# A two-layer field-interaction kernel: the second tile's products as 64x64 pieces, shared PSUM banks, and corner squares on GpSimd

### What does this kernel compute?

```python
# inputs (512, 32, 32), W0 (32*32, 128), W1 (32*128, 128), all float32
x, res = inputs, []
for W in (W0, W1):
    prev = x.shape[1]
    z = jnp.einsum('bhd,bmd->bhmd', inputs, x).reshape(b, n * prev, k)
    x = jnp.einsum('bpd,pj->bjd', z, W)
    res.append(x)
out = jnp.sum(jnp.concatenate(res, axis=1), axis=-1)     # (512, 256)
```

### Which lines change?

The second tile's products, 16 of 128 rows by 64 columns with 64 moving columns per round, become 32 of 64x64 with 32 moving columns. Second and narrow tile share PSUM banks (`side_ps`, two buffers of two banks; the narrow tile had one buffer), and the round's order becomes first, narrow, second. ScalarE copies the first tile in one activation and copies the narrow tile before the second. The corner squares move from VectorE to GpSimd. Half of the gram loads are issued by ScalarE. The staged products are cut into other parts for the loop's branches, and the order of batches in x changes with the new tiles.

```diff
-PARTS = (0, 3, 6, 9, 12, 15, 18, 22, STAGED)
+PARTS = (0, 0, 0, 4, 8, 12, 16, 21, STAGED)
...
-        t2_ps = [ctx.enter_context(nc.psum_tensor(f"t2_ps{k}", [P, 512], F32)) for k in range(2)]
-        te_ps = ctx.enter_context(nc.psum_tensor("te_ps", [P, 2, 512], F32))
+        side_ps = [ctx.enter_context(nc.psum_tensor(f"side_ps{k}", [P, 2, 512], F32)) for k in range(2)]
+        T2_COLS, TE_COLS = slice(0, 256), slice(256, 512)
...
-                for side in range(2):
-                    load_gram(0, side, slice(0, 128), range(0, 2))
...
+                for rows, slots, source in gram_pieces(0):
+                    sp.dma_start(gram[rows, 0, slots.start:slots.stop, :].rearrange("p k b -> p (k b)"), source)\
+                        .then_inc(gram_loaded, 16)
...
-                    pool.wait_ge(te_done, o - RING + 1)
+                    pool.wait_ge(t2_done, o - RING + 1)
...
+            def square_corners(o):
+                if o % PART_OCTS == 0:
+                    pool.wait_ge(x_loaded[o // PART_OCTS], 16)
+                if o >= 2:
+                    pool.wait_ge(te_done, o - 1)
+                corners = x[:, o * OCT:(o + 1) * OCT, :].rearrange("p g (n i) -> p g i n", i=4)[:, :, 0:4:3, :]
+                pool.tensor_tensor(xe[o % 2][:, :, FIELDS:X_COLS].rearrange("p g (c n) -> p g c n", c=2),
+                                   corners, corners, ALU.mult).then_inc(corners_made, 1)
...
-                corners = xs.rearrange("p (g n i) -> p g i n", g=OCT, i=4)[:, :, 0:4:3, :]
-                if o >= 2:
-                    dve.wait_ge(te_done, o - 1)
-                dve.tensor_tensor(xe[r][:, :, FIELDS:X_COLS].rearrange("p g (c n) -> p g c n", c=2),
-                                  corners, corners, ALU.mult).then_inc(products_made, 1)
...
-                for c in range(2):
-                    target = t1[:, :, c * SIDE_B + at:c * SIDE_B + at + QUAD_B].rearrange("p h (r b) -> p r h b", r=2)
-                    source = t1_ps[o % 2][:, :, c * 256:(c + 1) * 256].rearrange("p r (b h) -> p r h b", h=FIELDS)
-                    last = act.activation(target, source, ACT.Copy)
-                last.then_inc(t1_free, 1)
+                act.activation(t1[:, :, at:at + OCT_B].rearrange("p h (r b) -> p r h b", r=2),
+                               t1_ps[o % 2][:, :, :].rearrange("p r (b h) -> p r h b", h=FIELDS), ACT.Copy).then_inc(t1_free, 1)
...
                 copy_t1(o)
+                copy_te(o)
                 copy_t2(o)
-                copy_te(o)
...
-                for g in range(OCT):
-                    side, i = divmod(g, QUAD)
-                    batches = t2_ps[r][:, :].rearrange("p (c q i n) -> p c q i n", c=2, q=2, i=QUAD)[:, side, :, i, :]
-                    pe.matmul(batches[0:64], z2[r][:, g, 0:64], xb[k][:, :, g, HALF:FIELDS],
-                              start=True, stop=True, tile_position=(0, 0))
-                    last = pe.matmul(batches[64:128], z2[r][:, g, 64:128], xb[k][:, :, g, 0:HALF],
-                                     start=True, stop=True, tile_position=(0, 64))
-                last.then_inc(t2_done, 1)
...
+            def second_tile(k):
+                r = k % 2
+                cells = [side_ps[r][:, row, T2_COLS] for row in range(2)]
+                for g in range(OCT):
+                    for row in range(2):
+                        rows = slice(row * 64, row * 64 + 64)
+                        for col, others in enumerate((slice(HALF, FIELDS), slice(0, HALF))):
+                            pairs = slice(col * 64, col * 64 + 64)
+                            last = pe.matmul(cells[row][pairs, g * 32:(g + 1) * 32], z2[r][rows, g, pairs],
+                                             xb[k][rows, 2 * row:2 * row + 2, g, others],
+                                             start=True, stop=True, tile_position=(row * 64, col * 64))
+                last.then_inc(t2_done, 1)
...
-                                second_tile(k, chunk)
-                                narrow_tile(k, frees)
+                                narrow_tile(k, rounds, frees, emptied)
+                                second_tile(k)
```

More of the change, by code:

```diff
@@ L26 @@
 QUAD_B = QUAD * GROUP_B
+OCT_B = OCT * GROUP_B
 EXTRA = FIELDS // 2
@@ L44, with k61_kernel @@
 ROW_B = QUAD_B // 2
-PARTS = (0, 3, 6, 9, 12, 15, 18, 22, STAGED)
-def k50_kernel(nc, x_dims, w0_turned, w0_rows, w1, out):
+ROW_SETS = SIDE_B // ROW_B
+PARTS = (0, 0, 0, 4, 8, 12, 16, 21, STAGED)
+def k61_kernel(nc, x_dims, w0_turned, w0_rows, w1, out):
     with ExitStack() as ctx:
@@ L91, in k50_kernel @@
         t1_ps = [ctx.enter_context(nc.psum_tensor(f"t1_ps{k}", [P, 2, 512], F32)) for k in range(2)]
-        t2_ps = [ctx.enter_context(nc.psum_tensor(f"t2_ps{k}", [P, 512], F32)) for k in range(2)]
-        te_ps = ctx.enter_context(nc.psum_tensor("te_ps", [P, 2, 512], F32))
[L94 to L100, removed]
+        side_ps = [ctx.enter_context(nc.psum_tensor(f"side_ps{k}", [P, 2, 512], F32)) for k in range(2)]
+        t1_banks = [[t1_ps[k][:, row, :] for row in range(2)] for k in range(2)]
+        side_banks = [[side_ps[k][:, row, :] for row in range(2)] for k in range(2)]
+        T2_COLS, TE_COLS = slice(0, 256), slice(256, 512)
+        acc_ps = side_banks[1][1]
+        cube_ps = [acc_ps, side_banks[0][0]]
+        staged_ps = side_banks[1] + t1_banks[0] + side_banks[0] + t1_banks[1]
+        T1_SLOTS, SIDE_SLOTS = ((2, 3), (6, 7)), ((4, 5), (0, 1))
+        natural_ps = t1_banks[0] + side_banks[0] + t1_banks[1] + [side_banks[1][0]]
         d_row1 = nc.dram_tensor("d_row1", (P, FIELDS, J), F32, kind="Internal").ap()
@@ L139, in k50_kernel @@
         products_made = sem("products_made")
+        corners_made = sem("corners_made")
         t1_done = sem("t1_done")
@@ L160, in k50_kernel, with gram_pieces @@
         LATER = (CHUNK_OCTS, CHUNK_OCTS + 1)
+        def gram_pieces(side):
+            own = d_te[:, 0:FIELDS, :, :].rearrange("c (q m) h b -> q c m (h b)", q=BLOCKS)
+            for q, rows, slots in ((0, slice(0, 128), range(0, 2)), (1, slice(0, 96), range(2, 4)),
+                                   (3, slice(96, 128), range(2, 4)), (2, slice(0, 128), range(4, 5))):
+                width = len(slots) * SIDE_B
+                yield rows, slots, own[q, side, :, q * EIGHT * SIDE_B:].rearrange("m (g n) -> m g n", n=width)
         block = ctx.enter_context(nc.Block())
@@ L281, in store_te @@
                     .then_inc(te_slots_loaded, 16)
[L282 to L288, removed]
-                for side in range(2):
-                    load_gram(0, side, slice(0, 128), range(0, 2))
-                    load_gram(1, side, slice(0, 96), range(2, 4))
-                    load_gram(3, side, slice(96, 128), range(2, 4))
-                    load_gram(2, side, slice(0, 128), range(4, 5))
+                for rows, slots, source in gram_pieces(0):
+                    sp.dma_start(gram[rows, 0, slots.start:slots.stop, :].rearrange("p k b -> p (k b)"), source)\
+                        .then_inc(gram_loaded, 16)
             def store_out(c):
@@ L340, in _, with load_xb @@
                 pool.memset(xb[r][:, :, :, :], 0.0).then_inc(xb_cleared, 1)
-            for o in range(OCTS):
+            def load_xb(o):
                 r = o % RING
@@ L351, in _ @@
                         .then_inc(xb_loaded[r], 16)
+            def square_corners(o):
[6 more added lines that the diff above has]
+                                   corners, corners, ALU.mult).then_inc(corners_made, 1)
+            for o in range(RING):
+                load_xb(o)
+            square_corners(0)
+            square_corners(1)
+            for o in range(RING):
+                square_corners(o + 2)
+                load_xb(o + RING)
+            for o in range(RING + 2, CHUNK_OCTS):
+                square_corners(o)
+            for o in range(CHUNK_OCTS, CHUNK_OCTS + RING):
+                load_xb(o)
+            for o in range(CHUNK_OCTS, CHUNK_OCTS + 2):
+                square_corners(o)
+            for o in range(CHUNK_OCTS, CHUNK_OCTS + RING):
+                square_corners(o + 2)
+                load_xb(o + RING)
+            for o in range(CHUNK_OCTS + RING + 2, OCTS):
+                square_corners(o)
         @block.vector
@@ L431, in products @@
                                   half[:, :, :, 0:8].unsqueeze(4).broadcast_to(shape),
-                                  half[:, :, :, 8:16].unsqueeze(3).broadcast_to(shape), ALU.mult)
-                corners = xs.rearrange("p (g n i) -> p g i n", g=OCT, i=4)[:, :, 0:4:3, :]
-                if o >= 2:
-                    dve.wait_ge(te_done, o - 1)
-                dve.tensor_tensor(xe[r][:, :, FIELDS:X_COLS].rearrange("p g (c n) -> p g c n", c=2),
-                                  corners, corners, ALU.mult).then_inc(products_made, 1)
+                                  half[:, :, :, 8:16].unsqueeze(3).broadcast_to(shape), ALU.mult).then_inc(products_made, 1)
             def add_extra():
```

(75 more changed lines are left out.)

### What did one profiled run look like?

One profiled execution on the slowest core, in us unless ns is written; L12 is line 12 of the kernel. 1 busy time (PEld: TensorE's weight loads), 2 busy tenths in 40 slices (PEclk: granted clock), 3 DMA queues, 4 the chain that ended last, 5 costly groups with the idle time before them and its releaser, 6 DMA issues.

```text
span 142.4 us, 5362 instructions
## 1 busy us (share of the span) xinstructions
PE 134.3 (94%) x2384; PEld 101.9 (72%) x2384; DVE 65.1 (46%) x126; ACT 59.4 (42%) x111; POOL 36.5 (26%) x77
## 2 busy tenths in 40 slices
PE   6999499999997999999999999999999999999992
PEld 5743044439996997435888887799899978888881
DVE  0752920006997931995599800099989000000000
ACT  3057266868896986000020000189978830000011
POOL 8997000001775567200000000037550000000000
PEclk9999999999999999999999999999999999999999
DMA  4999998990999999559999263021110058636102
GB/s 129 318 365 359 238 241 200 296 284 24 331 341 285 280 320 397 185 191 339 368 456 258 51 209 123 0 78 51 53 42 0 0 106 193 133 78 224 45 0 74
DMA packets 18571, 27.29 MB, mean 192 GB/s; under 512 B 2112, under 2 KB 12096, under 8 KB 18112
## 3 DMA queue, kind: packets, MB, share of 16 engines
q1 hardware_dynamic: 16512, 25.04, 57.0%
q0 software_dynamic: 2048, 2.10, 5.1%
HBM read 16.65 MB, written 10.49 MB: 191 GB/s over the span
## 4 chain that ended last, share of the span: by engine, by line
PE 52%; SPq 23%; DMA 17%; issue 3%; ACT 2%; POOL 0%; POOLq 0%
SPq L222 10%; PE t_ps L706 10%; DMA d_te<-te 9%; PE t_ps L662 6%; PE t_ps L713 5%; PE t_ps L675 5%; PE t_ps L595 4%; PE t_ps L617 4%; PE t_ps L602 4%; DMA d_flip<-te 3%; PE t_ps L728 3%; SPq L288 3%; PE t_ps L624 3%; PE te_ps L690 3%; SPq L234 3%
## 5 line engine op out<-in xcount | busy, mean ns | idle before, releaser
L350 POOL DMA_DIRECT2D xb<-x_dims x64 | 32.0, 506 | 68.1 <-PE te_ps L690 68.0
L706 PE MATMUL t_ps<-t,v 128*128 128x256 f32 x128 | 28.1, 380 | 0.3 <-ACT t L523 0.3
L706 PEld LDWEIGHTS t_ps<-t,v 128*128 128x128 f32 x128 | 24.2, 190 | 4.5 <-issue 1.3
L416 DVE TENSOR_TENSOR z<-x 128x384 f32<-128x384 f32 x16 | 8.9, 558 | 31.5 <-PE t_ps L662 27.2
L516 ACT ACTIVATE t<-t_ps 128x512 f32<-128x512 f32 x32 | 17.4, 595 | 6.1 <-PE t_ps L662 6.1
L662 PE MATMUL t_ps<-xb,z 64*64 64x64 f32 x1024 | 18.6, 221 | 1.4 <-DMA xb<-x_dims 0.9
L662 PEld LDWEIGHTS t_ps<-xb,z 64*64 64x64 f32 x1024 | 16.8, 134 | 3.8 <-issue 1.9
L430 DVE TENSOR_TENSOR z<-x 128x1024 f32<-128x1024 f32 x16 | 19.5, 1221 | 0.0
L677 PE MATMUL t_ps<-xb,z 128*64 128x64 f32 x256 | 18.3, 225 | 0.0
L675 PE MATMUL t_ps<-xb,z 128*64 128x64 f32 x256 | 18.3, 225 | 0.0
L541 ACT ACTIVATE out_sb<-t_ps 128x256 f32<-128x256 f32 x2 | 0.8, 384 | 40.0 <-PE t_ps L724 22.4
(11 more groups left out here) (64 smaller groups left out, 129.2 us busy)
## 6 DMA issues: line engine op xcount, KB each, us to landing
d_te<-te SPq DMA_DIRECT2D x4, 768.0 KB, 9.9
w_sb<-w SPq DMA_DIRECT2D x8, 256.0 KB, 5.9
xb<-x_dims POOLq DMA_DIRECT2D x64, 32.0 KB, 4.7
x<-x_dims SPq DMA_DIRECT2D x4, 512.0 KB, 7.8
v<-d_row SPq DMA_DIRECT2D x1, 2048.0 KB, 8.9
d_row<-te SPq DMA_DIRECT2D x4, 256.0 KB, 3.5
d_flip<-te SPq DMA_DIRECT2D x4, 256.0 KB, 4.1
d_row<-flip SPq DMA_DIRECT2D x2, 512.0 KB, 12.7
```

Of the source, the lines that this page charges most:

```text
L350: pool.dma_start(xb[r][rows, b, :, :].rearrange("p g f -> p (g f)"), x_dims[rows, cols])\
L706: pe.matmul(cube, v1[:, h, :], t1[:, h, :], start=(h == 0), stop=False)
```

### How long did it take before?

| | |
|---|---|
| time, median of 3 runs | 142.78 us (142.53 to 144.11) |
| profiled execution | 144.18 us, span 142.4 us |
| TensorE busy (PE) | 134.3 us, 94% of the span |
| weight loads (PEld) | 101.9 us, 72% |
| VectorE (DVE) | 65.1 us, 46% |
| ScalarE (ACT) | 59.4 us, 42% |
| GpSimd (POOL) | 36.5 us, 26% |
| ScalarE copy of the second tile, line 523 | 16 of 597 ns |
| ScalarE copy of the first tile, line 516 | 32 of 595 ns |
| VectorE corner squares, line 436 | 16 of 389 ns |
| granted TensorE clock | 1.00 |

### Faster or slower?

Run time went up by 11.8%.

The changed kernel takes 161.33 us (median of 6 runs, 159.4 to 162.6), the kernel before 143.57 us in the same runs. The ratio is 1.118, 95% interval 1.1085 to 1.1276: slower by about 18 us. The ratio leaves out two runs of the changed kernel that were over 1.5% above its fastest, 162.04 and 162.6 us, and the second of these, with a span of 160.8 us, is the profiled execution shown here.

The account below looks back on a forecast made before the run. TensorE was taken to set the time, hardly idling from 29 to 138 us. Rounds -3.2, waits -0.8 and end +0.6 gave -3.4, so 139.4; with an allowance for longer loop code 139.7 us, range 137.0 to 142.4.

Parts of the forecast that it names:

- some allowance for the longer loop code: TensorE's loop, now longer code: the allowance that raised the forecast from 139.4 to 139.7 us.
- The sentence on the other side: Strongest opposing case: 64x64 records cost 18 to 20 ns, code waits each turn, 144.5 us; slower by over 1% 0.13.
- The rounds' gain: Second chunk's 16 product rounds: cheaper second tile and fewer shape changes save 0.2 us each, 3.2 us.
- the two paces that I had weighed: Second tile's half-column records: 17 ns each, costing 1.09 us with nothing gained, or near 11 ns, costing 0.7 us.
- The two waits: First chunk: last sums' 0.5 us wait for gram and part of the 1.9 us code wait; 0.8 us saved together.
- The 1.9 us among the weight products: TensorE's code wait among the weight products, whose parts are cut anew; part of it was to be saved.
- The end: Ahead of the last sums: the second tile is now last and its copy adds about 0.6 us.
- "Nothing else should take over": Product rounds: VectorE falls from 2.8 to about 2.4 us, ScalarE loses one activation a round; neither replaces TensorE as limit.

### Why was the prediction wrong?

**The main cause** of the measured outcome is that TensorE must load its loop's code again for the second chunk. It was shown from both sides. The old kernel with 64 products more in its loop that never run took 166.45 us instead of 142.6, and with 32 it took 143.3. The changed kernel with its loop shortened by 32 products took 141.07 us, and with 32 never-run products put back in their place 158.53: 17.5 us from code that is not executed. In the changed kernel's own trace seven packets of code of 16 KB were moved during the second chunk's rounds, where the kernel before moved none; TensorE did nothing for 2.38 us at the head of that chunk, and the first four of its rounds took 24.47 us instead of 11.66.

The Trainium skill's "Runtime: NRT & Kernel Launch", section "Instruction fetch mechanics", says that TensorE's instruction memory is refilled in blocks of 16 KiB and that a taken branch to code outside the present window stops until it is fetched; the trace agrees in the packets' size and in the stop at the head of the second chunk. The same section says that crossing into the next block is mostly hidden; the trace differs, since with the staged products ahead of the loop TensorE stopped for 1.4 to 2.0 us at each 126 records or so.

**The step that failed** is "some allowance for the longer loop code": 0.3 us stood for what measured about 18. The sentence on the other side had the mechanism ("the longer loop body brings code waits at each turn"), but as a small wait at a turn, 144.5 us in all. It is no wait at a turn but a chain: the seven packets came one after the other, 3.3 to 4.4 us apart, from 88.6 to 111.0 us, TensorE stopped for them again and again in four rounds, and the clock added to it. The granted clock was 0.50 in the round after the last stop, which took 4.49 us instead of 2.75, and 0.83 over the first 32 sums, which took 16.9 us instead of 14.05. In the four rounds between, waiting and clock overlap, and no run separates them. The clock fell from 1.00 to 0.50 at the end of the 2.38 us in which TensorE did nothing. The Trainium skill's "TensorE: Matmul & The Clock Gate", part 1, says that the throttled clock is the default and activity releases it; the trace agrees.

**The rounds' gain**, forecast as 0.2 us a round and 3.2 in all, was less than half of that. The eight rounds of the first chunk, where code and clock were in order, before and after (stretch, length, busy time of TensorE, its weight loads, VectorE, ScalarE and GpSimd with their instructions in brackets, clock, DMA share, GB/s):

```profile
31.91:55.39 23.48, 22.57 (x1025) 20.67 (x1025) 16.77 (x30) 19.89 (x38) 13.71 (x28) 1.00 0.90 274
31.32:53.77 22.45, 21.56 (x1282) 20.39 (x1281) 16.63 (x24) 17.65 (x29) 17.91 (x34) 1.00 0.92 285
```

Of the 1.03 us between them, 0.37 is a shorter wait for xb (0.55 after 0.92), so some 0.08 a round is left; a round without such a wait took about 2.75 us after 2.81. One clean round of the changed kernel, first, narrow and second tile, and the start of the next:

```profile
36.89 1.16 PE L694 MATMUL t_ps<-xb,z 64*64 64x64 f32 x64
37.98 0.66 PE L712 MATMUL side_ps<-xb,xe 64*48 64x64 f32 x32
38.44 1.12 PE L725 MATMUL side_ps<-xb,z 64*64 64x32 f32 x64
39.62 1.16 PE L694 MATMUL t_ps<-xb,z 64*64 64x64 f32 x64
```

From the first start to the last end the second tile's 64 records of 32 columns take 1.12 us, and the first tile's 64 records of 64 columns 1.16. Half the columns bought nearly nothing: of the two paces that I had weighed, the first tile's was the right one, and the other, near 11 ns a record, had no row behind it and was seen in no run.

**The two waits**, forecast to give 0.8 us together: the first chunk did end 1.9 us earlier, more than I had counted, and TensorE waited 0.3 us for gram instead of 0.5. The last gram load started 3.5 us earlier (82.99 after 86.48), but took 4.37 us to land instead of 2.74. The 1.9 us among the weight products stayed. **The end**, where the second tile's copy was to cost 0.6: the gap ahead of the second chunk's sums grew from about 0.35 to 1.30 us where no code was missing (the kernel with half of the narrow products left out), so by 0.95. In that trace the granted clock was 0.89 over the first 32 sums behind the gap, and they took 15.72 us instead of 14.05. In another kernel a gap of 1.35 us left the clock at 1.00 (the one with the staged products ahead of the loop and 32 never-run products at its end), so this second cost does not always come.

**"Nothing else should take over"** held in the changed kernel: TensorE's waits name neither VectorE nor ScalarE, and GpSimd only for 1.3 us at the start, as before. But its reason failed for VectorE, which was to fall from 2.8 to 2.4 us a round without the corner squares: the two stretches above have 24 operations of it in 16.63 us, four a round, and had 30 in 16.77, five a round. The four that stayed took longer; why was not tested. Where rounds became shorter than 2.4 us, with the staged products' branches taken out of them, TensorE did come to wait for VectorE, in rounds of up to 2.86.

What the change is worth without the loads can only be estimated. The kernel with half of the narrow products left out took 141.07 us; with 0.28 a round for them in the second chunk (2.75 - 2.47), 2.2 us, and nothing for the first chunk, it would take about 143 us: no gain over the 142.5 of the kernel before in those runs.

### What carries over to other kernels?

In this kernel the length of TensorE's loop was a cost with a cliff: 64 more products cost 24 us without one of them running, 32 cost less than 1. Before splitting products into smaller ones in a long loop, count what goes round, look at the instruction queue's packets and when they move, and add never-run code of the same length to the old kernel: one run tells whether the cliff is near, though not the exact price (24 us there, 18 with the change). "issue" waits on TensorE together with a falling clock and more packets are the sign.

### What was not expected of the hardware?

The loop's length alone does not decide. A loop of 393 products without branches loaded its code again (17 packets, 170.9 us), and the same loop with 32 never-run products at its end did not stop in the second chunk (10 packets, 154.84 us). What decides between them is open; no run varied the loop's place by itself.

The two branches in each round cost more than the change was to bring. With the staged products moved out of the loop, a round of the changed products without any branch took 2.34 us (102.69 to 105.03), against about 2.75 with them, at the same clock of 1.00. The difference lies where the branches stood: from the narrow tile's start to the second tile's it is 0.45 us without and 0.46 with them, from the first tile's to the narrow tile's 0.98 and 1.09, from the second tile's to the next first tile's 0.91 and 1.18.
